# Two attention layers with mixtures of experts: query and key pieces written to DRAM once and repeated when read back

## The chip, the cores and the metric

The kernel runs on one core of a Trainium2 chip. The metric is the device time in microseconds of one execution, median over the runs; lower is better. The five engines are TensorE (PE in the profile), VectorE (DVE), ScalarE (ACT), GpSimd (POOL) and SyncE (SP), which issues DMAs. Sixteen DMA engines move the data.

## The reference

The input x has 16 sequences of 256 tokens of width 128. Two layers follow one another, each of the form x + attention(layernorm(x)) + experts(layernorm(x)).

- Layer 0: 16 heads of width 8, `scores = clip(q @ k.T / sqrt(8), -10, 10)`, a causal mask, softmax, times v, output product. Beside it a top-1 router sends each token to one of 8 experts with a capacity of 512.
- Layer 1: attention over 38 fixed offsets behind each token (0 to 32, 48, 64, 96, 128, 192) with a bias for each offset and head, a sigmoid gate on the result, output product. Beside it top-2 routing over 8 experts with a hidden width of 512, and a shared expert.

All inputs and the output are float32.

## The kernel before

Scores are matrix products in bfloat16 that must be nearly as exact as float32. So each query and key is cut into three bfloat16 pieces: a high part, a middle part and a low part. A score is the sum of six products of pieces (high*low, high*high, high*middle, low*high, middle*middle, middle*high), and all six come from one matrix product whose contraction runs over 48 rows: 6 terms x 8 numbers of a head. The tiles `qs` and `ks` hold for each half h2 of the heads (rows 0 to 47 and 64 to 111) these 48 rows: for queries high, high, high, low, middle, middle; for keys low, high, middle, high, middle, high. Each row is 8 KB long: 8 pairs of heads x 512 tokens, bfloat16.

The work goes in steps of 512 tokens (two sequences), 8 steps for each layer. In step s:

- PE's `project` (L1484) makes queries and keys of step s + 2; ACT's `project` (L1242) writes their high parts into `parts` (128 partitions x 3 pieces x 512 tokens), first the query's, then the key's. DVE's `split` (L667) makes the rest, POOL's `low` (L476) the middle and the low part (L479, L481), first the query's, then the key's.
- In `parts` the 64 partitions of a half are 8 numbers x 8 pairs. The matrix products want the 8 numbers on partitions and the pairs side by side. SyncE makes this turn through DRAM: `spread` (L297) writes the pieces to `scr_q` and `scr_k`, and `load` (L312) reads 48 rows for each half back into `qs` and `ks`. Both tensors and both tiles are there twice, for even and odd steps.
- In the version before, `spread` writes each piece as many times as it stands in the 48 rows: a DMA for each piece and half (L304), 12 for a step, with the repeats made by a stride of 0 on the source side. `load` then is one DMA of 48 rows x 8 KB for each half and tensor (L321), 4 for a step.

SyncE is one queue, in order. In layer 0 a step's order there is (L362): `spread(s + 2)`, at its end a wait until all writes of it have landed (L310); `load(s + 2)`, which waits until all scores of step s are made (L315); in the first two steps a fill of DRAM slots for the experts with x (L347, 2,048 rows of 512 B each), in the first two also the loads of bias tables (L334). In layer 1 (L386) it is `spread(s + 2)`, the copies of the row maxima of the next two sequences (`load_maxima`, L323, L329), `load(s + 2)`, and in the first two steps a fill of 3,072 rows. A copy of maxima reads 24 partitions of `mT` and writes 3 partitions x 8 pairs x 256 tokens of `qs`; it waits for ACT's turn of the maxima (L1388).

Who waits for these: PE's first score or rank product of a step waits for the loads (`qk_in`, L1545 and L1752). In layer 1 each sequence's first score waits for its maxima (`m_in`, L1741). ACT's `project` of the next step waits until the writes have landed (L1244), since `parts` is there once.

Of the kernel before, what the change touches and what calls it, by code (L numbers as in the profile page):

```python
# [13 lines left out]
BF16 = mybir.dt.bfloat16  # L14
# [5 lines left out]
P = 128  # L20
B, T, D = 16, 256, 128
H, DK = 16, 8
# [3 lines left out]
SC = ST * P  # L26
# [2 lines left out]
TERMS = 6  # L29


PLACES = {"q": ((0, 3, 1), (4, 2, 1), (3, 1, 1)), "k": ((1, 3, 2), (2, 2, 2), (0, 1, 1))}
HROWS = 48
EPS = 1e-5
SCALE = DK ** -0.5
# [2 lines left out]
BLK = 64  # L38
NB = T // BLK
PAIRS = H // 2  # L40
# [24 lines left out]
def build(nc, x, wqkv0, wout0, wg0, w_exp0, b_exp0, wqkv1, bqkv1, wout1, bout1, wgate1, bgate1, pos_bias,  # L65
          gate_w, gate_b, w1, b1, w2, b2, ws1, bs1, ws2, bs2, out):

    scr_q = nc.dram_tensor("scr_q", (2, P, PAIRS * SC), BF16, kind="Internal").ap()
    scr_k = nc.dram_tensor("scr_k", (2, P, PAIRS * SC), BF16, kind="Internal").ap()
    scr_line = nc.dram_tensor("scr_line", (2, H, LINE), F32, kind="Internal").ap()  # L70
    x_slots = nc.dram_tensor("x_slots", (BLOCKS * SLOTS, D), F32, kind="Internal").ap()
    y_slots0 = nc.dram_tensor("y_slots0", (B * T, D), F32, kind="Internal").ap()
# [2 lines left out]
    with ctx:  # L75
        def sb(name, shape, dt=F32):
            return ctx.enter_context(nc.sbuf_tensor(name, shape, dt))

        def sem(name):
            return ctx.enter_context(nc.semaphore(name))  # L80
# [27 lines left out]
        at, block_bufs = 2 * TW, {}  # L108
# [58 lines left out]
        parts = {}  # L167
# [3 lines left out]
        qs = [sb(f"qs{u}", [P, PAIRS, SC], BF16) for u in range(2)]  # L171
        ks = [sb(f"ks{u}", [P, PAIRS, SC], BF16) for u in range(2)]
# [20 lines left out]
        hi_done, rest_done, mid_done, lo_done = sem("hi_done"), sem("rest_done"), sem("mid_done"), sem("lo_done")  # L193
        v_out, logits_out = sem("v_out"), sem("logits_out")
        scratch_in = sem("scratch_in")
        qk_in = [sem(f"qk_in{u}") for u in range(2)]
# [70 lines left out]
        def _(sp):  # L267
# [28 lines left out]

            def spread(step):  # L297

                for w, scr, n in (("q", scr_q, 0), ("k", scr_k, 1)):
                    for i, (done, count) in enumerate(((hi_done, 2 * step + n + 1), (mid_done, 2 * step + n + 1), (lo_done, 2 * step + n + 1))):  # L300
                        sp.wait_ge(done, count)
                        first, copies, stride = PLACES[w][i]
                        for h2 in range(2):
                            sp.dma_start(bass.AP(tensor=scr.tensor,  # L304
                                                 offset=scr.offset + (P * (step % 2) + BLK * h2 + DK * first) * PAIRS * SC,
                                                 ap=[[SC, BLK], [DK * stride * PAIRS * SC, copies], [1, SC]]),
                                         bass.AP(tensor=parts[w][:].tensor,
                                                 offset=parts[w][BLK * h2:BLK * (h2 + 1), i, :].offset,
                                                 ap=[[3 * SC, BLK], [0, copies], [1, SC]])).then_inc(scratch_in, 16)
                sp.wait_ge(scratch_in, 192 * (step + 1))  # L310

            def load(step):  # L312

                if step >= 2:
                    sp.wait_ge(scored, 2 * UNITS * (step - 1))  # L315
                else:
                    sp.wait_ge(consts, 5)
                for scr, to in ((scr_q, qs), (scr_k, ks)):
                    for h2 in range(2):
                        rows = slice(BLK * h2, BLK * h2 + HROWS)  # L320
                        sp.dma_start(to[step % 2][rows].rearrange("r a t -> r (a t)"), scr[step % 2, rows, :]).then_inc(qk_in[step % 2], 16)  # L321

            def load_maxima(m):  # L323

# [6 lines left out]
            def load_table(to, a, heads_at, done):  # L331

                for u, h2 in enumerate(heads_at):
                    sp.dma_start(to[BLK * u:BLK * (u + 1)],  # L334
                                 bass.AP(tensor=scr_line.tensor, offset=scr_line.offset + (a * H + h2) * LINE,
                                         ap=[[1, BLK], [2 * LINE, PAIRS], [1, T]])).then_inc(done, 16)

            spread(0)
            load(0)
            spread(1)  # L340
            load(1)

# [875 lines left out]
        def _(act):  # L1218
# [22 lines left out]

            def project(step, first):  # L1242
                if not first:
                    act.wait_ge(scratch_in, 192 * step)  # L1244
                act.wait_ge(q_ps, step + 1)
                if layer[0]:
                    act.activation(parts["q"][:, 0, :], psA[:], ACT.Identity, bias=bqkg[:, 0:1]).then_inc(hi_done, 1)
                else:
                    act.activation(parts["q"][:, 0, :], psA[:], ACT.Copy).then_inc(hi_done, 1)
                act.wait_ge(k_ps, step + 1)  # L1250
                if layer[0]:
                    act.activation(parts["k"][:, 0, :], psB[:], ACT.Identity, bias=bqkg[:, 1:2]).then_inc(hi_done, 1)
                else:
                    act.activation(parts["k"][:, 0, :], psB[:], ACT.Copy).then_inc(hi_done, 1)
# [215 lines left out]
        def _(pe):  # L1470
# [70 lines left out]
            def score(n, i):  # L1541

                c = UNITS * n + i
                if i == 0:
                    pe.wait_ge(qk_in[n // 2 % 2], 64 * (n // 4 + 1))  # L1545
                if c >= 2:
                    pe.wait_ge(exp_done, c - 1)
                score_unit(n, i, psS[c % 2], HROWS, scored)
# [199 lines left out]
            def rank(m, i):  # L1748

                n = m + B  # L1750
                if i == 0:
                    pe.wait_ge(qk_in[n // 2 % 2], 64 * (n // 4 + 1))  # L1752
                if m == 0 and i == 0:
                    pe.wait_ge(exp_done, UNITS * B)
                    pe.wait_ge(table_step, 7)
# [1 line left out]
                for w in range(2):  # L1757
# [7 lines left out]
                    for c, (p, b, at) in enumerate(cells):  # L1765
                        width = BLK * (b + 1)
                        for h2 in range(2):
                            r = BLK * h2
# [246 lines left out]
```

## Time and profile before

| | |
|---|---|
| median of 3 runs | 996.37 us (993.46 to 998.17) |
| profiled execution, whole | 997.4 us |
| profiled execution, span | 995.3 us |
| mean granted TensorE clock | 0.828 of full speed |
| PE / DVE / ACT / POOL busy | 72% / 60% / 36% / 32% |
| DMA | 114.98 MB, mean 116 GB/s |

The span is what the profiler sees between the first and the last instruction; the whole execution is a little longer. A share of busy time is a mean over stages: start (0 to 44 us), layer 0 (to about 305), layer 1's attention (to about 716), and the expert blocks of layer 1 behind it.

### The profile page before, as it was taken

To read this page: it belongs to the slowest core of one execution; us is meant where nothing else is said; L and a number is where in the kernel's file an instruction comes from. 1 tells how busy PE (TensorE), PEld (TensorE's weight loads), DVE (VectorE), ACT (ScalarE), POOL (GpSimd) and SP (SyncE) were. 2 spreads that over 40 slices of the span, in tenths; PEclk is the share of its full clock that TensorE was granted. 3 is DMA by queue.
4 is the path that set the end of the run, shared out by engine and by line. 5 is a ranking of instruction groups with operands and counts; after the bars stand their busy time and mean duration, and the time that the engine had idled before them with its cause. 6 is when DMAs were issued, how large, how long until landed. Compare 5 with 4: busy or idle time off the path is not lost.

```text
span 995.3 us, 21770 instructions
## 1 busy us (share of the span) xinstructions
PE 713.3 (72%) x8338; PEld 514.4 (52%) x8338; DVE 594.3 (60%) x1467; ACT 359.6 (36%) x596; POOL 321.9 (32%) x322
## 2 busy tenths in 40 slices
PE   2457547528765677777976767787589999999960
PEld 1235335416642345554654545565358888887640
DVE  3269989807682578887878798889512222221432
ACT  2357426405533043343342424232324333343320
POOL 5233558833154231301010105775000000003775
PEclk8568869959975587777788878788789999999995
DMA  7849927557316631707151416331116666661222
GB/s 194 177 104 211 215 62 172 135 119 170 87 49 128 149 82 33 183 18 176 23 110 36 96 22 133 87 85 45 55 37 192 192 185 191 188 198 54 85 74 72
DMA packets 102781, 114.98 MB, mean 116 GB/s; under 512 B 11998, under 2 KB 89292, under 8 KB 99532
## 3 DMA queue, kind: packets, MB, share of 16 engines
q1 hardware_dynamic: 95276, 97.05, 40.7%
q0 software_dynamic: 7424, 16.79, 5.9%
q8 instruction: 57, 0.93, 0.4%
q14 instruction: 24, 0.20, 0.1%
HBM read 72.47 MB, written 46.18 MB: 119 GB/s over the span
## 4 chain that ended last, share of the span: by engine, by line
PE 28%; DVE 27%; POOL 14%; issue 10%; DMA 10%; ACT 5%; SPq 5%; DVEq 0%; POOLq 0%; ACTq 0%
DVE wide_all L953 6%; POOL tables L628 6%; DMA tables<-in_L_ffn_w 5%; PE psS L1535 4%; PE psN L1964 4%; POOL x_slots L524 4%; DVE wide_all L686 3%; DVE granules L961 3%; PE psS L1769 3%; PE psN L1570 2%; ACT XN L1238 2%; PE psS L1775 2%; DMA qs<-mT 2%; PE psA L1487 2%; SPq L402 1%
## 5 line engine op out<-in xcount | busy, mean ns | idle before, releaser
L1394 ACT ACTIVATE wide_all<-wide_all 128x1024 f32<-128x1024 f32 x80 | 84.5, 1057 | 203.9 <-DVE wide_all L953 192.5
L1535 PE MATMUL psS<-qs,ks 48*64 48x256 bf16 (+7 forms) x2048 | 118.7, 259 | 38.4 <-DVE wide_all L953 28.2
L686 DVE SCALAR_TENSOR_TENSOR wide_all<-wide_all,cap 128x1024 f32<-128x1024 f32 x80 | 110.0, 1391 | 57.9 <-ACT wide_all L1283 57.6
L1535 PEld LDWEIGHTS psS<-qs,ks 48*64 48x64 bf16 (+1 forms) x2048 | 95.6, 120 | 82.7 <-DVE wide_all L953 35.6
L628 POOL DMA_INDIRECT tables<-y_slots,slots_at x64 | 61.4, 959 | 236.4 <-DMA y_slots<-tables 217.2
L961 DVE TENSOR_REDUCE granules<-psS 128x8 f32<-128x512 f32 x160 | 105.9, 685 | 24.5 <-PE psS L1775 23.2
L1570 PE MATMUL psN<-wide_all,vals 128*32 128x192 f32 (+3 forms) x2048 | 106.4, 345 | 13.9 <-DVE wide_all L686 10.4
L1769 PE MATMUL psS<-ks,qs 48*64 48x128 bf16 (+3 forms) x1024 | 74.9, 265 | 48.7 <-DVE granules L961 43.0
L1283 ACT ACTIVATE wide_all<-psS 128x1024 f32<-128x1024 f32 x80 | 80.9, 1022 | 59.8 <-PE psS L1535 58.6
L953 DVE TENSOR_TENSOR wide_all<-psS,tables 128x512 f32<-128x512 f32 (+2 forms) x192 | 86.3, 505 | 26.3 <-PE psS L1535 26.2
L1457 ACT ACTIVATE wide_all<-psS,tables 128x256 f32<-128x256 f32 x160 | 62.8, 474 | 107.0 <-PE psS L1954 54.1
L1570 PEld LDWEIGHTS psN<-wide_all,vals 128*32 128x32 f32 x2048 | 61.5, 122 | 47.2 <-issue 12.2
L479 POOL CAST q_parts<-q_rest 128x512 bf16<-128x512 f32 x16 | 10.7, 667 | 230.9 <-DVE q_rest L672 185.7
L1769 PEld LDWEIGHTS psS<-ks,qs 48*64 48x64 bf16 x1024 | 46.2, 121 | 72.7 <-DVE granules L961 40.3
L1964 PE MATMUL psN<-tables,wide_all 128*128 128x128 f32 x640 | 79.2, 277 | 0.0
L1954 PE MATMUL psS<-tables 128*128 128x256 f32 x320 | 75.6, 380 | 0.9 <-DVE tables L1149 0.9
L1964 PEld LDWEIGHTS psN<-tables,wide_all 128*128 128x128 f32 x640 | 74.5, 192 | 1.2
L605 POOL DMA_INDIRECT x_slots<-XN,slots_at x64 | 61.5, 961 | 19.4 <-issue 19.4
L1954 PEld LDWEIGHTS psS<-tables 128*128 128x128 f32 x320 | 57.8, 190 | 7.4 <-DVE tables L1149 1.2
L1775 PE MATMUL psS<-tables,two_ident 128*64 128x256 bf16 (+2 forms) x768 | 57.8, 263 | 0.0
L1162 DVE COPY tables<-psN 128x256 f32<-128x256 f32 x40 | 17.0, 424 | 58.8 <-PE psN L1964 58.8
L474 POOL TENSOR_TENSOR rstd<-var_eps,minus_half 128x4 f32<-128x4 f32 x16 | 19.5, 1221 | 98.4 <-DVE var_eps L649 98.3
(239 smaller groups left out, 1072.7 us busy)
## 6 DMA issues: line engine op xcount, KB each, us to landing
tables<-in_L_ffn_w SPq DMA_DIRECT2D x80, 256.0 KB, 2.9
qs<-scr_q SPq DMA_DIRECT2D x32, 384.0 KB, 6.2
ks<-scr_k SPq DMA_DIRECT2D x32, 384.0 KB, 9.5
scr_q<-q_parts SPq DMA_DIRECT2D x32, 192.0 KB
scr_k<-k_parts SPq DMA_DIRECT2D x32, 192.0 KB
tables<-x_slots SPq DMA_DIRECT2D x40, 128.0 KB, 2.2
y_slots<-tables SPq DMA_DIRECT2D x40, 128.0 KB, 2.9
scr_q<-q_parts SPq DMA_DIRECT2D x32, 128.0 KB
```

Source lines behind the costliest of these rows:

```text
L628: pool.indirect_dma_start(picked[:, t, k, :], None, y_slots, bass.IndirectOffsetOnAxis(ap=slots_at[:, k, t:t + 1], axis=0))\
L686: dve.scalar_tensor_tensor(out=to, in0=to, scalar=CLIP_LO, in1=top, op0=ALU.max, op1=ALU.min).then_inc(clipped, 1)
L953: last = dve.tensor_tensor(to[:, :, at:at + width], psS[1][:, :, at:at + width], key_table[:, p0:p0 + 3:2, 0:width], ALU.add)
L961: dve.tensor_reduce(out=granules[:, 16 * i + 8 * w:16 * i + 8 * (w + 1)], in_=psS[0][:, w, :].rearrange("p (g c) -> p g c", c=BLK), axis=A ...
L1283: act.activation(probs[i].rearrange("p (a c) -> p a c", a=2), psS[(UNITS * n + i) % 2][:], ACT.Exp, scale=SCALE).then_inc(exp_done, 1)
L1394: act.activation(probs[i], probs[i], ACT.Exp).then_inc(exp_done, 1)
L1535: last = pe.matmul(ps[r:r + BLK, w, at:at + width], kb[r:r + rows, p, t0 + BLK * b:t0 + BLK * (b + 1)], qb[r:r + rows, p, t0 + BLK * b:t0 ...
L1570: last = pe.matmul(psN[u][VW * g:VW * (g + 1), to:to + width], vals[n % VB][:, b, p, :], probs[i][:, from_:from_ + width], start=(k == 0 a ...
L1769: pe.matmul(psS[0][r:r + BLK, w, at:at + width], qb[r:r + HROWS, p, t0 + BLK * b:t0 + BLK * (b + 1)], kb[r:r + HROWS, p, t0:t0 + width], s ...
L1775: last = pe.matmul(psS[0][BLK * h2:BLK * (h2 + 1), w, at:at + width], two_ident[:], query_parts[:, h2, p, T - width:T], start=False, stop= ...
L1954: pe.matmul(psS[u][:, c // 2, c % 2 * SLOTS:(c % 2 + 1) * SLOTS], block_bufs["w1", u][:, c * P:(c + 1) * P], block_bufs["xT", u], start=Tr ...
L1964: last = pe.matmul(psN[u][:, t * D:(t + 1) * D], wide[u][:, c * SLOTS + t * P:c * SLOTS + (t + 1) * P], block_bufs["w2", u][:, c * D:(c + ...
```

## The change

Each piece is written to DRAM once, for both halves in one DMA: 6 write DMAs for a step. The scratch tensors now hold 3 pieces x 8 rows for each half. The repeats are made when the pieces are read: three DMAs for each half and tensor (12 for a step), each for a run of places in the 48 rows: for queries the high part three times, low and middle part once as one run, the middle part once; for keys the low part, then high and middle part twice as one repeated run, then the high part. Where a run is repeated, the source pattern has the copies outermost, with stride 0. The order of the writes is query high, key high, query middle, query low, key middle, key low. The counts of the waits follow.

```diff
-PLACES = {"q": ((0, 3, 1), (4, 2, 1), (3, 1, 1)), "k": ((1, 3, 2), (2, 2, 2), (0, 1, 1))}
+KEPT = {"q": (0, 2, 1), "k": (1, 2, 0)}
+RUNS = {"q": ((0, 0, 1, 3), (3, 1, 2, 1), (5, 2, 1, 1)), "k": ((0, 0, 1, 1), (1, 1, 2, 2), (5, 1, 1, 1))}
...
-    scr_q = nc.dram_tensor("scr_q", (2, P, PAIRS * SC), BF16, kind="Internal").ap()
+    scr_q = nc.dram_tensor("scr_q", (2, 2, 3, DK, PAIRS * SC), BF16, kind="Internal").ap()
...
             def spread(step):
 
-                for w, scr, n in (("q", scr_q, 0), ("k", scr_k, 1)):
-                    for i, (done, count) in enumerate(((hi_done, 2 * step + n + 1), (mid_done, 2 * step + n + 1), (lo_done, 2 * step + n + 1))):
-                        sp.wait_ge(done, count)
-                        first, copies, stride = PLACES[w][i]
-                        for h2 in range(2):
-                            sp.dma_start(bass.AP(tensor=scr.tensor,
-                                                 offset=scr.offset + (P * (step % 2) + BLK * h2 + DK * first) * PAIRS * SC,
-                                                 ap=[[SC, BLK], [DK * stride * PAIRS * SC, copies], [1, SC]]),
-                                         bass.AP(tensor=parts[w][:].tensor,
-                                                 offset=parts[w][BLK * h2:BLK * (h2 + 1), i, :].offset,
-                                                 ap=[[3 * SC, BLK], [0, copies], [1, SC]])).then_inc(scratch_in, 16)
-                sp.wait_ge(scratch_in, 192 * (step + 1))
+                for n, i in ((0, 0), (1, 0), (0, 1), (0, 2), (1, 1), (1, 2)):
+                    w, scr, done = "qk"[n], (scr_q, scr_k)[n], (hi_done, mid_done, lo_done)[i]
+                    sp.wait_ge(done, 2 * step + n + 1)
+                    sp.dma_start(scr[step % 2, :, KEPT[w][i]].rearrange("h d (a t) -> h (d a) t", a=PAIRS),
+                                 parts[w][:, i, :]).then_inc(scratch_in, 16)
+                sp.wait_ge(scratch_in, 96 * (step + 1))
...
-                for scr, to in ((scr_q, qs), (scr_k, ks)):
+                for w, scr, to in (("q", scr_q, qs), ("k", scr_k, ks)):
                     for h2 in range(2):
-                        rows = slice(BLK * h2, BLK * h2 + HROWS)
-                        sp.dma_start(to[step % 2][rows].rearrange("r a t -> r (a t)"), scr[step % 2, rows, :]).then_inc(qk_in[step % 2], 16)
+                        for place, part, length, copies in RUNS[w]:
+                            at, rows = BLK * h2 + DK * place, DK * length * copies
+                            from_ = scr[step % 2, h2, part]
+                            sp.dma_start(to[step % 2][at:at + rows].rearrange("r a t -> r (a t)"),
+                                         bass.AP(tensor=from_.tensor, offset=from_.offset,
+                                                 ap=[[0, copies], [PAIRS * SC, DK * length], [1, PAIRS * SC]])).then_inc(qk_in[step % 2], 16)
...
-                    act.wait_ge(scratch_in, 192 * step)
+                    act.wait_ge(scratch_in, 96 * step)
...
-                    pe.wait_ge(qk_in[n // 2 % 2], 64 * (n // 4 + 1))
+                    pe.wait_ge(qk_in[n // 2 % 2], 192 * (n // 4 + 1))
```

## Rows read from the trace of the kernel before

**Rows 1.** The page: busy time by engine, and the chain that ended last.
```profile
PE 713.3 (72%) x8338; PEld 514.4 (52%) x8338; DVE 594.3 (60%) x1467; ACT 359.6 (36%) x596; POOL 321.9 (32%) x322
...
PE 28%; DVE 27%; POOL 14%; issue 10%; DMA 10%; ACT 5%; SPq 5%; DVEq 0%; POOLq 0%; ACTq 0%
DVE wide_all L953 6%; POOL tables L628 6%; DMA tables<-in_L_ffn_w 5%; PE psS L1535 4%; PE psN L1964 4%; POOL x_slots L524 4%; DVE wide_all L686 3%; DVE granules L961 3%; PE psS L1769 3%; PE psN L1570 2%; ACT XN L1238 2%; PE psS L1775 2%; DMA qs<-mT 2%; PE psA L1487 2%; SPq L402 1%
```

**Rows 2.** Waits of SyncE's queue, whole span: us in total, times, longest.
```profile
SPq L321 <- DMA scr_k<-k_parts: 10.4, 7, 2.0
```

**Rows 3.** Timeline at the start: start us, us, instruction, [idle before <-releaser].
```profile
15.11 4.37 SPq L304 DMA_DIRECT2D scr_q<-q_parts  x6
19.53 3.87 SPq L304 DMA_DIRECT2D scr_k<-k_parts  x6
...
24.87 0.80 SPq L321 DMA_DIRECT2D qs<-scr_q  x2
...
43.98 1.06 PE L1535 MATMUL psS<-qs,ks 48*64 48x256 bf16 x12 [1.14 <-ACT bqkg L1315]
```

**Rows 4.** Timeline at the change of layer.
```profile
304.85 0.69 ACT L1247 ACTIVATE q_parts<-psA,bqkg 128x512 bf16<-128x512 f32 x1 [1.47 <-PE psA L1487]
...
308.86 1.15 POOL L481 TENSOR_TENSOR k_parts<-k_rest,k_parts 128x512 bf16<-128x512 f32 x1
...
309.58 3.87 SPq L304 DMA_DIRECT2D scr_k<-k_parts  x6
...
314.93 0.77 SPq L321 DMA_DIRECT2D qs<-scr_q  x2
...
327.69 0.64 PE L1769 MATMUL psS<-ks,qs 48*64 48x256 bf16 x6 [5.72 <-issue]
...
348.05 1.73 SPq L329 DMA_DIRECT2D qs<-mT  x2
```

**Rows 5.** Timeline of the first two steps of layer 1.
```profile
356.62 5.89 SPq L304 DMA_DIRECT2D scr_q<-q_parts  x6
...
371.94 1.57 SPq L329 DMA_DIRECT2D qs<-mT  x2
...
394.76 0.88 SPq L321 DMA_DIRECT2D qs<-scr_q  x2
...
422.83 1.61 SPq L329 DMA_DIRECT2D qs<-mT  x2
...
425.94 0.63 PE L1535 MATMUL psS<-qs,ks 51*64 51x256 bf16 x12 [0.37 <-DMA qs<-mT]
```

**Rows 6.** Windows: us, busy of PE, PEld, DVE, ACT, POOL; clock, DMA share, GB/s.
```profile
446.01:446.27 0.26, 0.00 (x0) 0.00 (x0) 0.00 (x0) 0.26 (x2) 0.00 (x0) 1.00 0.18 47
...
100.00:103.00 3.00, 1.60 (x40) 1.08 (x40) 2.90 (x6) 2.15 (x5) 2.87 (x2) 1.00 1.01 347
26.57:26.87 0.30, 0.00 (x0) 0.00 (x0) 0.00 (x0) 0.00 (x0) 0.30 (x1) 0.50 1.68 382
317.00:326.00 9.00, 4.28 (x7) 1.27 (x5) 1.50 (x2) 1.97 (x3) 4.75 (x6) 0.69 1.01 155
```

**Rows 7.** DMA issues: count, KB each, median us to landing.
```profile
qs<-scr_q SPq DMA_DIRECT2D x32, 384.0 KB, 6.2
ks<-scr_k SPq DMA_DIRECT2D x32, 384.0 KB, 9.5
...
tables<-scr_line SPq DMA_DIRECT2D x6, 512.0 KB, 10.4
x_slots<-in_L_attn_x SPq DMA_DIRECT2D x2, 1536.0 KB, 14.2
```

**Rows 8.** Window of layer 0's last ten exponentials, L1283 alone: ACT busy, clock, share.
```profile
269.00:305.00 36.00, 10.02 (x10) 0.76 0.13 38
```

**Rows 9.** The chain, two of its pieces: start us, us, what.
```profile
206.21 8.25 DMA x_slots<-XN,slots_at
...
372.75 2.24 DMA qs<-mT
```

More of the change, by code:

```diff
@@ L66, in build @@
           gate_w, gate_b, w1, b1, w2, b2, ws1, bs1, ws2, bs2, out):
-    scr_q = nc.dram_tensor("scr_q", (2, P, PAIRS * SC), BF16, kind="Internal").ap()
-    scr_k = nc.dram_tensor("scr_k", (2, P, PAIRS * SC), BF16, kind="Internal").ap()
+    scr_q = nc.dram_tensor("scr_q", (2, 2, 3, DK, PAIRS * SC), BF16, kind="Internal").ap()
+    scr_k = nc.dram_tensor("scr_k", (2, 2, 3, DK, PAIRS * SC), BF16, kind="Internal").ap()
     scr_line = nc.dram_tensor("scr_line", (2, H, LINE), F32, kind="Internal").ap()
@@ L1751, in rank @@
                 if i == 0:
-                    pe.wait_ge(qk_in[n // 2 % 2], 64 * (n // 4 + 1))
+                    pe.wait_ge(qk_in[n // 2 % 2], 192 * (n // 4 + 1))
                 if m == 0 and i == 0:
```

## The prediction

> **What bounds the kernel now.** I read the page's table of busy time first, then the chain that ended last. No engine is full [rows 1], and the chain by engine is shared by PE, DVE and POOL; DMA has 10% of it, and by line most of that is weights of the last stage and the small copies of the maxima [rows 1]. So the round trip of queries and keys through DRAM is nearly hidden today. The next view is SyncE's own waits, since one queue issues all of this: of the round trip itself only the wait ahead of L321, for the last write, shows: 7 times, 10.4 us in all [rows 2]. What the reader must see is how much room there is before it shows. Three places tell. At the start the first score runs at 43.98 us, released by ACT, after loads issued at 24.87 [rows 3]. At the change of layer the first rank product, at 327.69 us, comes behind loads issued at 314.93 [rows 4]. In the second layer the score behind a step's first copy of maxima waits 0.37 us for that copy's landing [rows 5]: no slack behind it. And the copy stands on SyncE's queue behind the step's writes and SyncE's wait for them (L310), 28.1 us after the loads of the step before were issued (394.76 to 422.83).
>
> **What is removed and added.** Bytes first. A step wrote 6 pieces x 128 rows x 1 KB for queries and as many for keys, 1.5 MB in 12 DMAs; it will write 0.75 MB in 6. It read 1.5 MB in 4 DMAs of 48 rows x 8 KB; it reads the same bytes in 12 DMAs, 3 for each half and tensor. On SyncE 12 issues of writes go at about 0.65 us each (3.87 us for six [rows 3]) and 6 stay: 3.9 us less. Eight more loads at 0.40 us [rows 3] are 3.2 us more. On issue alone the edit is even. High parts first costs nothing: the key's high part is ACT's next product after the query's.
>
> The question is how the new DMAs spread over the 16 engines. Before, each destination or source counted 64 rows or 48 outermost, and the trains filled all engines: DMA share 1.01 in windows of either [rows 6]. One DMA of before is narrow: the copy of maxima at L329, whose destination counts 3 rows outermost and whose source counts 24. Its packets have a window to themselves: 0.26 us, share 0.18, 47 GB/s [rows 6]. Three of sixteen engines are 0.1875. 12 KB over 0.26 us is 47 GB/s. So a DMA whose slowest dimension counts 3 ran on 3 engines. The new forms are of that kind: the write's DRAM side counts h = 2 outermost (against 128 partitions); the load of the query's high part counts 3 copies of 8 rows (against 24); the key's middle run 2 copies of 16 rows (against 32); single pieces count 8 rows.
>
> The Trainium skill, "DMA: Bandwidth & Descriptors", section "Why a DMA increments its semaphore by 16 and not by 1", states this as a rule: the number of engines is the largest up to 16 that divides both sides' slowest dimension, and on this kind of queue it is the lowest-numbered engines each time. Its section "Rules for kernel authors" names a leading zero-stride broadcast as a case. By that rule, the trace agrees with 3 for the maxima; no view here shows which three.
>
> I take 2 engines for each write, 3 and 2 for the two repeated loads, 8 for single pieces, 16 for the run of two, always from the same first engine (the costliest reading; that they lie apart is a rival), so that two engines carry:
> - Writes of a step: 6 x 64 KB = 393,216 B each.
> - Loads of a step, in 8 KB rows: query half 8+1+1, key half 1+16+1, both halves 56 rows = 458,752 B each, against 12 rows each before.
>
> Prices of one engine. Writes at full width moved 347 GB/s at share 1.01 [rows 6]: 21.7 GB/s per engine, so the six writes take 18.1 us. Loads at full width held 155 GB/s at share 1.01, 9.7 GB/s per engine; at the start of a train, ahead of the crowd, they moved 382 GB/s, 23.9 per engine [rows 6]. Two engines alone are nearest to the uncrowded row: 19.2 us. The crowded row gives 47.3 us, kept for the slow rival. By the skill's figure of about 27 GiB/s per engine (same page, "Specifications") a load would be about 15.8 us, an estimate; no window here shows it.
>
> A round (pieces ready, written, waited for, loaded) is then 18.1 us, 1.5 us from last write issue to load issue (309.58 + 3.87 to 314.93 [rows 4]), 1.7 us from load issue to the train's first packets (24.87 to 26.57 [rows 3, 6]), 19.2 us: **40.5 us**. Writes of the next step queue behind the load on the same two engines, so rounds don't overlap.
>
> **The sum, against the profiled execution's 997.4 us.**
> - Layer 0. First load lands at 15.1 + 2.0 (lead of the first write, taken as a load's plus 0.3) + 18.1 + 1.5 + 1.7 + 19.2 + 1.0 = 58.6 us; seven more rounds make 342.1. The tables' loads (6 x 512 KB) and two 1 MB fills (2,048 rows of 512 B) between them [rows 7] are 320 KB per engine, 15.1 us more at the writes' price: 357.2. Then the last step's ten exponentials and what follows, 269.0 to 304.85 [rows 4, 8], 35.9 us: layer 1's first high part at 393.1 against 304.85, **+88.2**. The steps were 32.6 us on average ((304.85 - 43.98) / 8), below 40.5: the round takes over as the bound. POOL's wait at 206 to 214 [rows 9] moves inside it.
> - Change of layer. From that high part to the first maxima landed: 2.0 and two rounds, 83, and 1 more for the maxima queued behind the second load = 84.0; before, 348.05 + 2.2 (the landing of such a copy [rows 9]) - 304.85 = 45.4. **+38.6**.
> - Layer 1. In the step with no load ahead of its writes, 356.62 + 2.0 + 18.1 + 1.5 = 378.2 against 371.94 [rows 5]: +6.3. In the next five, load issue to maxima issue is 1.7 + 19.2 + 18.1 + 1.5 = 40.5 against 28.1 (394.76 to 422.83): 5 x 12.4 = 62. The two 1.5 MB fills [rows 7] sit in the same queue, 96 KB per engine, 4.5 us each: 9. **+77.3**. Maxima are in the score's path with 0.37 us of wait, so nothing hides this. The last two steps write nothing.
>
> Sum 204.1; 997.4 + 204.1 = 1201.5, called **1200 us**. The profile's time is 1.0 us above the median of the three runs, which does not matter here. The last 280 us (expert blocks) don't touch these lines: 0.
>
> What could make this less: the three-engine and eight-engine pieces let their engines go on to the next DMA early, and steps catch up while a round is short; I allow a third of the 204 us: 1130. What more: a load price between the two rows, 28 us a load over 15 rounds, +132: 1335. That is the forecast's own range.
>
> **Rivals.**
> - *Narrow on one side only.* The lowering could split 128 partitions evenly with the 2 x 64 form, or the traces' unseen choice of engines could rotate, so that narrow DMAs lie beside each other. Loads narrow alone: round 27 us, under the steps; what is left is the first load (+3), the change of layer (+6), two short steps (+8): 1014. Writes narrow alone: 31 us; start and change of layer +30, layer 1 +3.4 x 6 = +20, some 10 in layer 0: 1057. For it: that the page shows no engine numbers. Against: the maxima copy's two sides also counted differently (3 and 24), and it took 3.
> - *Every DMA at full width, not slower.* Then half the written bytes and six fewer issues count. At the change of layer POOL ends the key's low part at 310.01 [rows 4]; the last write would be issued at 310.7 and not 313.45, and the load 2.7 us sooner; the rank product follows it. POOL's 8.25 us wait for its scatters [rows 9], if it lies beside a step's load, shrinks by the same. 5 us off: 992. It decides if the outermost count does not set the width; the share of 0.18 speaks against.
> - *Crowded price on two engines.* If 9.7 GB/s is an engine's own pace for 8 KB rows, a load takes 47.3 us: +28.1 x 15 rounds: 1620. Against it: 23.9 GB/s per engine in the first 0.3 us of a train.
>
> **Chances.** Forecast 0.66; one side only 0.17; full width 0.11; crowded price 0.06. A measurement of this kernel tells about 0.5%, 5 us, from no change. Faster by more: half of the full-width case, 0.05. Within: the other half and a bit of the next, 0.07. Slower: 0.88. The range runs from 1010, which takes in one side only, to 1340; what is outside is the full-width case, the crowded price and some tail. The likeliest case's own range is 1130 to 1335.
>
> **What would show each step.** In windows of writes or loads the DMA share would fall from 1.0 to 0.12 to 0.2, at about 45 to 50 GB/s. The landing of the query loads would go from 6.2 us to 10 or more, of the key loads from 9.5 [rows 7] to 20. SyncE's wait for its last write ahead of L321 would grow from 10 us to over 100 in all; PE's waits for DMA (qs<-scr, qs<-mT), now a few tenths each [rows 5], would be microseconds each. First score at about 58 us; first score of layer 1 some 127 us later than now; the expert blocks unchanged in length. Wrong if the share stays near 1 in those windows (full width), if the writes' windows alone are full (loads only), or if two engines move well under 40 GB/s together (crowded price).

## The result: 1241 us against 996, slower by a quarter

| | before | after |
|---|---|---|
| median | 996.01 us (4 runs, 993.46 to 998.17) | 1240.96 us (4 runs, 1240.65 to 1244.0) |
| ratio | | 1.2467, 95% interval 1.2432 to 1.2503 |
| span of the profiled execution | 995.3 us | 1238.6 us |
| DMA | 114.98 MB | 102.38 MB |
| mean granted TensorE clock | 0.828 | 0.772 |

Ratios are of executions in the fast state alone; one of the four of `maxima_act` (1191.17 us) and one of the kernel before (1010.36 us) lay over 1.5% above the fastest of their kernel and are left out, from the time given for `maxima_act` too.

12.6 MB less were moved and it took 243 us more of span. The page of the changed kernel, busy time by engine and the chain that ended last, against [rows 1]:

```profile
PE 762.3 (62%) x8338; PEld 543.3 (44%) x8338; DVE 597.7 (48%) x1467; ACT 358.3 (29%) x596; POOL 314.9 (25%) x322
...
SPq 35%; DMA 25%; PE 17%; DVE 9%; POOL 7%; issue 6%; ACT 1%; DVEq 0%; POOLq 0%; ACTq 0%
SPq L303 24%; DMA scr_k<-k_parts 14%; SPq L318 5%; POOL tables L627 5%; DMA tables<-in_L_ffn_w 4%; PE psN L1963 3%; DMA ks<-scr_k 3%; DMA qs<-mT 3%; PE psS L1534 3%; DVE wide_all L952 2%; PE psN L1569 2%; PE psS L1768 2%; SPq L282 2%; PE psS L1774 2%; DVE granules L960 1%
```

The chain was shared by PE, DVE and POOL before. Now SyncE's queue and the DMAs hold 60% of it, where they held 15%, and the longest pieces are the round trip's: the writes (L303), their landing, the loads (L318). Every engine has as many instructions as before and more idle time; PE alone is busy markedly longer (49 us, at a lower clock).

Windows of the changed kernel in one step of layer 1, SyncE alone (its busy column is empty, so the columns are us, clock, DMA share, GB/s). The first seven lie in a load, the rest in the writes behind it:

```profile
684.50:687.50 3.00, 1.00 0.74 145
687.50:690.50 3.00, 1.00 0.48 93
690.50:693.50 3.00, 1.00 0.22 82
693.50:696.50 3.00, 1.00 0.16 63
696.50:699.50 3.00, 0.53 0.12 52
699.50:702.50 3.00, 0.50 0.13 52
702.50:705.50 3.00, 0.84 0.12 47
706.00:709.00 3.00, 1.00 0.16 54
709.00:712.00 3.00, 1.00 0.14 48
...
715.00:718.00 3.00, 0.50 0.14 48
718.00:721.80 3.80, 0.50 0.13 47
```

Two engines of sixteen are 0.125. The load starts on many engines (the run of 16 rows, the single pieces) and after 12 us only two are left, which by the prediction's working are those with the key's repeated run. The writes stand at 0.13 to 0.16 for 16 us, at 47 to 54 GB/s, where a train of before stood at 1.01 and 347 [rows 6].

SyncE's timeline, one issue of layer 0 and a step of layer 1 (start us, us, instruction), against the loads at 394.76 and the maxima at 422.83 [rows 5]:

```profile
132.50 18.31 SPq L303 DMA_DIRECT2D scr_k<-k_parts  x1
...
550.05 3.20 SPq L318 DMA_DIRECT2D qs<-scr_q  x6
553.29 3.02 SPq L318 DMA_DIRECT2D ks<-scr_k  x6
556.35 0.62 SPq L346 DMA_DIRECT2D x_slots<-in_L_attn_x  x1
560.95 0.58 SPq L303 DMA_DIRECT2D scr_q<-q_parts  x1
561.75 7.66 SPq L303 DMA_DIRECT2D scr_k<-k_parts  x1
569.45 10.26 SPq L303 DMA_DIRECT2D scr_q<-q_parts  x2
579.76 5.63 SPq L303 DMA_DIRECT2D scr_k<-k_parts  x2
593.36 1.54 SPq L328 DMA_DIRECT2D qs<-mT  x2
```

From load issue to maxima issue 43.3 us, where it was 28.1. Single issues of a write last 7.66 us here and 18.31 us in layer 0: behind a train that is still on its way the first issue goes through (560.95, 0.58 us) and the next is held. Where this ends on PE (timeline; the first score, the first score of layer 1, the score behind the maxima above), against 43.98 [rows 3] and 425.94 [rows 5]:

```profile
58.71 1.06 PE L1534 MATMUL psS<-qs,ks 48*64 48x256 bf16 x12 [13.06 <-DMA ks<-scr_k]
...
500.93 1.06 PE L1534 MATMUL psS<-qs,ks 51*64 51x256 bf16 x12 [17.18 <-DMA qs<-mT]
...
596.39 0.95 PE L1534 MATMUL psS<-qs,ks 51*64 51x256 bf16 x8 [15.17 <-DMA qs<-mT]
```

And in sum, PE's and SyncE's waits over the whole span (us in total, times, longest), against [rows 2]:

```profile
PE psS L1534 <- DMA qs<-mT: 91.6, 8, 17.2
PE psS L1534 <- DMA ks<-scr_k: 83.4, 8, 17.5
...
SPq L318 <- DMA scr_k<-k_parts: 74.8, 9, 9.6
SPq L328 <- DMA scr_k<-k_parts: 44.8, 6, 8.9
```

The first of these waits was, in the kernel before:

```profile
PE psS L1535 <- DMA qs<-mT: 5.0, 8, 1.5
```

The length of each stage, from the profiled executions (first score; layer 1's first high part on ACT; first score of layer 1; last output product of the attention into `psA`; end), with the kernels of the experiments below. Each row is one execution: `order_only` and `column_loads`, which take as long as the kernel before, differ from it by up to 5 us in a stage, so a difference of that size between two rows can be chance.

| kernel | to first score | layer 0 | change of layer | layer 1 | rest |
|---|---|---|---|---|---|
| before | 44.0 | 260.8 | 48.1 | 360.2 | 282.2 |
| after | 58.7 | 354.9 | 87.3 | 456.2 | 281.5 |
| writes_wide | 47.9 | 275.8 | 60.5 | 379.7 | 278.3 |
| loads_wide | 53.2 | 313.5 | 73.6 | 425.3 | 278.0 |
| both_wide | 44.0 | 275.1 | 56.2 | 363.8 | 277.2 |
| q_writes_narrow | 46.7 | 283.9 | 59.8 | 384.2 | 281.4 |
| split_loads | 45.4 | 279.1 | 54.6 | 366.2 | 278.3 |
| rows16_loads | 43.8 | 266.6 | 50.4 | 360.3 | 280.5 |
| order_only | 43.7 | 259.2 | 48.2 | 364.0 | 277.4 |
| column_loads | 43.5 | 256.5 | 47.5 | 365.2 | 280.8 |
| one_load | 44.0 | 255.4 | 45.0 | 366.1 | 279.2 |
| one_load_act | 44.1 | 256.3 | 46.2 | 398.9 | 282.5 |
| maxima_act | 56.8 | 351.9 | 78.1 | 416.1 | 278.7 |

### The profile page after: what moved, and what is told of

Its sections match the earlier page's. It is cut to its first block, busy times and chain, and to the rows that moved or that the text cites. A ratio compares the mean times of both kernels' runs of the same rounds, so it can differ in the third digit from the quotient of the medians.

```text
span 1238.6 us, 21802 instructions
## 1 busy us (share of the span) xinstructions
PE 762.3 (62%) x8338; PEld 543.3 (44%) x8338; DVE 597.7 (48%) x1467; ACT 358.3 (29%) x596; POOL 314.9 (25%) x322
## 2 busy tenths in 40 slices
DMA packets 88029, 102.38 MB, mean 83 GB/s; under 512 B 9534, under 2 KB 74540, under 8 KB 84780
## 4 chain that ended last, share of the span: by engine, by line
SPq 35%; DMA 25%; PE 17%; DVE 9%; POOL 7%; issue 6%; ACT 1%; DVEq 0%; POOLq 0%; ACTq 0%
SPq L303 24%; DMA scr_k<-k_parts 14%; SPq L318 5%; POOL tables L627 5%; DMA tables<-in_L_ffn_w 4%; PE psN L1963 3%; DMA ks<-scr_k 3%; DMA qs<-mT 3%; PE psS L1534 3%; DVE wide_all L952 2%; PE psN L1569 2%; PE psS L1768 2%; SPq L282 2%; PE psS L1774 2%; DVE granules L960 1%
## 5 line engine op out<-in xcount | busy, mean ns | idle before, releaser
L1534 PE MATMUL psS<-qs,ks 48*64 48x256 bf16 (+7 forms) x2048 | 133.2, 281 | 206.6 <-DMA qs<-mT 91.6
L1534 PEld LDWEIGHTS psS<-qs,ks 48*64 48x64 bf16 (+1 forms) x2048 | 106.9, 132 | 256.8 <-DMA qs<-mT 94.3
L1393 ACT ACTIVATE wide_all<-wide_all 128x1024 f32<-128x1024 f32 x80 | 84.5, 1057 | 314.5 <-DVE wide_all L952 302.3
L685 DVE SCALAR_TENSOR_TENSOR wide_all<-wide_all,cap 128x1024 f32<-128x1024 f32 x80 | 106.8, 1347 | 122.8 <-ACT wide_all L1282 121.8
L1569 PE MATMUL psN<-wide_all,vals 128*32 128x192 f32 (+3 forms) x2048 | 119.7, 378 | 12.2 <-DVE wide_all L685 7.8
L1768 PE MATMUL psS<-ks,qs 48*64 48x128 bf16 (+3 forms) x1024 | 80.8, 281 | 72.9 <-DVE granules L960 40.6
L1456 ACT ACTIVATE wide_all<-psS,tables 128x256 f32<-128x256 f32 x160 | 62.8, 474 | 108.8 <-DVE tables L1155 54.7
L1768 PEld LDWEIGHTS psS<-ks,qs 48*64 48x64 bf16 x1024 | 49.0, 128 | 101.8 <-issue 52.6
L1569 PEld LDWEIGHTS psN<-wide_all,vals 128*32 128x32 f32 x2048 | 67.3, 133 | 51.0 <-issue 17.2
L604 POOL DMA_INDIRECT x_slots<-XN,slots_at x64 | 61.4, 960 | 19.4 <-issue 19.4
L1774 PE MATMUL psS<-tables,two_ident 128*64 128x256 bf16 (+2 forms) x768 | 62.5, 280 | 0.0
L473 POOL TENSOR_TENSOR rstd<-var_eps,minus_half 128x4 f32<-128x4 f32 x16 | 19.4, 1212 | 148.5 <-DVE var_eps L648 148.5
L1578 PE MATMUL psB<-wT,heads 128*128 128x128 f32 x64 | 17.4, 418 | 61.5 <-DVE k_rest L674 55.8
```

What stands on the lines that cost most here:

```text
L685: dve.scalar_tensor_tensor(out=to, in0=to, scalar=CLIP_LO, in1=top, op0=ALU.max, op1=ALU.min).then_inc(clipped, 1)
L1393: act.activation(probs[i], probs[i], ACT.Exp).then_inc(exp_done, 1)
L1534: last = pe.matmul(ps[r:r + BLK, w, at:at + width], kb[r:r + rows, p, t0 + BLK * b:t0 + BLK * (b + 1)], qb[r:r + rows, p, t0 + BLK * b:t0 ...
L1569: last = pe.matmul(psN[u][VW * g:VW * (g + 1), to:to + width], vals[n % VB][:, b, p, :], probs[i][:, from_:from_ + width], start=(k == 0 a ...
L1768: pe.matmul(psS[0][r:r + BLK, w, at:at + width], qb[r:r + HROWS, p, t0 + BLK * b:t0 + BLK * (b + 1)], kb[r:r + HROWS, p, t0:t0 + width], s ...
L1774: last = pe.matmul(psS[0][BLK * h2:BLK * (h2 + 1), w, at:at + width], two_ident[:], query_parts[:, h2, p, T - width:T], start=False, stop= ...
```

## The experiments

The code cuts leave out the names of new semaphores and the counts of the waits, which follow the number of DMAs.

**Undoing the narrow forms, one side and both.** `writes_wide`, with one DMA for a half and so 64 rows outermost:

```diff
-                    sp.dma_start(scr[step % 2, :, KEPT[w][i]].rearrange("h d (a t) -> h (d a) t", a=PAIRS),
-                                 parts[w][:, i, :]).then_inc(scratch_in, 16)
+                    for h2 in range(2):
+                        sp.dma_start(scr[step % 2, h2, KEPT[w][i]].rearrange("d (a t) -> (d a) t", a=PAIRS),
+                                     parts[w][BLK * h2:BLK * (h2 + 1), i, :]).then_inc(scratch_in, 16)
```

> The changed kernel, but each piece is written by two DMAs, one for a half (64 rows outermost, not 2 x 64); the loads stay as changed. Theory A (the outermost count sets how many DMA engines a DMA uses, and two engines carry all narrow ones): the writes of a step take about 5 us instead of 17, the loads still 21. Round 29 us, under layer 0's mean step of 32.6; what stays is the first load (+3 against the kernel before), short steps of layer 0 (+15), the change of layer (+13), layer 1 (+5): about 1030 us, range 1010 to 1070. DMA share in the write trains near 1. Rival B (the loss is due to the repeated reads or to the number of load DMAs, not to the writes): no less than 1200 us, since the loads are untouched.

Measured: 1044.19 us, ratio to before 1.0509 (1.046 to 1.0557). An edit that touches only the writes takes away 197 of the 245 us, so rival B is out. Layer 1, 96 us too long after the change, is 20 too long here.

`loads_wide`, with each repeated run loaded once for each copy:

```diff
-RUNS = {"q": ((0, 0, 1, 3), (3, 1, 2, 1), (5, 2, 1, 1)), "k": ((0, 0, 1, 1), (1, 1, 2, 2), (5, 1, 1, 1))}
+RUNS = {"q": ((0, 0, 1), (1, 0, 1), (2, 0, 1), (3, 1, 2), (5, 2, 1)), "k": ((0, 0, 1), (1, 1, 2), (3, 1, 2), (5, 1, 1))}
...
-                                                 ap=[[0, copies], [PAIRS * SC, DK * length], [1, PAIRS * SC]])).then_inc(qk_in[step % 2], 16)
+                                                 ap=[[PAIRS * SC, DK * length], [1, PAIRS * SC]])).then_inc(qk_in[step % 2], 16)
```

> The changed kernel, but each repeated run is loaded once for each copy, by a DMA of its own (8 or 16 rows outermost, 18 load DMAs for a step and not 12); the writes stay as changed, 2 x 64. Theory A: load trains fall from 21 to 7 to 9 us (18 rows of 8 KB on each of eight engines), write trains stay at 17. Round 28 us; layer 1 gets 4 us a step and the first and the change of layer some 25 together: about 1045 us, range 1020 to 1080. Rival B (the number of load DMAs and SyncE's issue time cost): six more issues of 0.5 us a step make it slower than the changed kernel, above 1241 us.

Measured: 1143.96 us, 1.1508 (1.1451 to 1.1566). In the right direction against rival B (97 us less than the changed kernel with six more issues a step), but outside the range. The windows of this kernel, a write train and the load train behind it (us, busy of the engines, clock, share, GB/s), show which price was wrong:

```profile
630.50:646.50 16.00, 7.62 (x132) 5.59 (x128) 5.75 (x12) 3.38 (x5) 0.00 (x0) 0.82 0.14 49
674.10:690.70 16.60, 10.90 (x130) 6.55 (x130) 12.31 (x24) 4.90 (x6) 3.53 (x4) 0.90 0.66 94
```

The writes are as expected. The load, expected in 7 to 9 us, takes 16.6: DMAs of 8 and 16 rows move 94 GB/s together at a share of 0.66, where two engines alone moved 52.

`both_wide` joins both edits:

> Both edits: pieces still written once and repeated when read, all DMAs with 8 or more rows outermost. Theory A: the whole loss goes; half the written bytes are saved: about 992 us, range 984 to 1002. Rival B (writing once and reading back repeatedly is itself slow, whatever the form): well over 1050 us.

Measured: 1015.38 us, 1.0202 (1.0167 to 1.0238). Of the 245 us all but 19 are gone, so the two narrow forms are what made the change slow. Over this kernel narrow loads alone cost 29 us (writes_wide), narrow writes alone 129 (loads_wide) and both 226, more than the sum, so a part of either alone is hidden. But the 992 us that were expected aren't there.

**Why both_wide stays 2% behind.** `split_loads` is the kernel before with its writes untouched and its loads cut into the same 18 DMAs:

```diff
-                for scr, to in ((scr_q, qs), (scr_k, ks)):
+                for scr, to, runs in ((scr_q, qs, (8, 8, 8, 16, 8)), (scr_k, ks, (8, 16, 16, 8))):
                     for h2 in range(2):
-                        rows = slice(BLK * h2, BLK * h2 + HROWS)
-                        sp.dma_start(to[step % 2][rows].rearrange("r a t -> r (a t)"), scr[step % 2, rows, :]).then_inc(qk_in[step % 2], 16)
+                        at = BLK * h2
+                        for n_rows in runs:
+                            rows = slice(at, at + n_rows)
+                            at += n_rows
+                            sp.dma_start(to[step % 2][rows].rearrange("r a t -> r (a t)"), scr[step % 2, rows, :]).then_inc(qk_in[step % 2], 16)
```

> The kernel before (writes with their repeats, two DMAs a piece) with its 48-row loads cut into the runs of both_wide: 8, 8, 8, 16, 8 rows for queries and 8, 16, 16, 8 for keys, 18 DMAs a step. The kernel both_wide came out 2.0% slower than before, with load trains of 14.5 to 20 us in place of 9.2 to 11.1. Theory A (the form of the loads alone does that: DMAs of 8 rows keep to 8 engines and to 8 neighbouring partitions): about 1015 us, range 1008 to 1022, trains of 15 to 18 us. Rival B (reading the same DRAM rows several times, or the pieces written once, does it): 996 us and trains of 10.

Measured: 1020.61 us, 1.0262 (1.0221 to 1.0302). Without any piece written once or read twice the loss is there in full, so the form of the loads does it. What writing once saves comes to the 5 us between this and both_wide, and as the two intervals overlap, it may be nothing.

`column_loads` cuts each 48-row load into four of 2 KB rows:

```diff
-                        sp.dma_start(to[step % 2][rows].rearrange("r a t -> r (a t)"), scr[step % 2, rows, :]).then_inc(qk_in[step % 2], 16)
+                        for a in range(0, PAIRS, 2):
+                            sp.dma_start(to[step % 2][rows, a:a + 2].rearrange("r a t -> r (a t)"),
+                                         scr[step % 2, rows, a * SC:(a + 2) * SC]).then_inc(qk_in[step % 2], 16)
```

> The kernel before with each 48-row load cut into four by columns (2 KB rows), 16 DMAs a step, all 48 rows outermost. Theory A (width and not the number of issues): load trains stay near 10 us, 996 to 1000 us. Rival C (12 more issues at 0.4 us on SyncE's queue are what costs in both_wide): 1010 us or more.

Measured: 994.44 us, 0.9987 (0.9961 to 1.0014). Twelve more issues a step cost nothing that can be measured; rival C is out.

`rows16_loads` is split_loads with runs of (16, 16, 16) for both:

> The kernel before with each 48-row load cut into three of 16 rows, 12 DMAs a step, each on all 16 engines (one row each). It tells apart two readings of split_loads (trains of 15 to 18 us) and one_load (6.4 to 9.2 us at 17% more bytes). Theory A2 (rows on neighbouring SBUF partitions hold one another up, and the fewer neighbouring partitions are written at a time the slower): trains of 12 to 15 us, between 48 and 8 rows, 1003 to 1014 us. Rival F (only the number of engines counts: 8-row loads are slow since they use 8 of 16): trains stay at 10 us, 994 to 998 us.

Measured: 1005.42 us, 1.007 (1.0041 to 1.01). All 16 engines are in use and it is still slower than with 48 rows. So the number of engines is not all. And `one_load` goes the other way, rows 0 to 111 in one DMA, with the 16 rows between the halves filled once with constants:

```diff
+            for scr in (scr_q, scr_k):
+                for u in range(2):
+                    sp.dma_start(scr[u, HROWS:BLK, :], ks[0][HROWS:BLK].rearrange("r a t -> r (a t)")).then_inc(ones_in, 16)
+            sp.wait_ge(ones_in, 64)
...
-                    for h2 in range(2):
-                        rows = slice(BLK * h2, BLK * h2 + HROWS)
-                        sp.dma_start(to[step % 2][rows].rearrange("r a t -> r (a t)"), scr[step % 2, rows, :]).then_inc(qk_in[step % 2], 16)
+                    rows = slice(0, BLK + HROWS)
+                    sp.dma_start(to[step % 2][rows].rearrange("r a t -> r (a t)"), scr[step % 2, rows, :]).then_inc(qk_in[step % 2], 16)
```

> The kernel before with one load for queries and one for keys, rows 0 to 111 (both halves and the 16 rows between, which DRAM holds as copies of the constant rows), 17% more bytes in 2 DMAs a step. Theory A2 (what holds a full-width load at 160 GB/s is that its rows lie on 48 neighbouring partitions): trains of 6 to 8 us, 990 to 994 us. Rival D (a load is held by its bytes): trains of 11 to 12 us, 997 to 1000 us.

Measured: 990.31 us, 0.9953 (0.9928 to 0.9978): faster than before, by about half a per cent, with 17% more bytes in each load. A window in a load train of each, in the same step of layer 1, for both_wide (8 and 16 rows), rows16_loads, the kernel before (48 rows) and one_load (112 rows), each from its own trace:

```profile
569.20:585.80 16.60, 9.64 (x136) 6.16 (x138) 13.85 (x27) 4.90 (x6) 3.53 (x4) 0.94 0.74 113
```
```profile
603.00:615.00 12.00, 9.50 (x138) 5.85 (x130) 8.91 (x17) 4.90 (x6) 0.98 (x2) 1.00 1.01 144
```
```profile
595.80:605.30 9.50, 8.70 (x118) 5.33 (x118) 6.45 (x13) 3.84 (x5) 0.00 (x0) 1.00 0.91 151
```
```profile
589.80:596.30 6.50, 5.04 (x38) 2.70 (x38) 3.23 (x7) 0.66 (x1) 0.00 (x0) 0.50 0.91 277
```

With all 16 engines in use, at shares of 0.91 to 1.01, 144 to 151 GB/s go into 16 or 48 neighbouring partitions and 277 into 112 (each with what other DMAs moved in the window). So the number of engines does not settle the rate of a load; how many neighbouring rows one DMA covers does, and not the number of DMAs, as column_loads shows. That these rows hold one another up where they land, in SBUF, is argued and not shown: each of these kernels also reads as many neighbouring rows of DRAM as it writes partitions, and no run changes one side alone. The Trainium skill, "SBUF — State Buffer", section "Door 1: The DMA port swizzle (why `[64,N]` ≈ `[32,N]`)", has a mechanism for the landing side: what counts is how many of SBUF's 16 DMA ports the partitions reach, 4 neighbours share one, and by its table 8 rows reach 2 ports, 16 reach 4, 48 of one half reach 8, and 112 over both halves all 16. The traces agree with that order, and with the step from one half to both above all (151 to 277 GB/s), hardly with the step from 16 rows to 48, which doubles the ports (144 to 151). They don't agree with a fixed rate, as 16 rows at a time reached 144 GB/s, over the 109 that 4 of 16 shares of its 435 GB/s would make (an estimate from that page).

**Whether the cost is the sum on two engines.** `q_writes_narrow` is both_wide with three of six writes in the narrow form, the query's:

> The kernel both_wide (1015 us) with only the query's three writes in the narrow form, 2 x 64 outermost; the key's stay wide. loads_wide, with all six narrow, was at 1144. Theory A (two engines carry all narrow writes one after another, 2.75 us each, and the sum counts only from where it passes the time in which the pieces become ready): write trains near 9 to 10 us in place of 17, mostly hidden: 1020 to 1045 us. Rival G (each narrow write costs its share): halfway, about 1080 us.

Measured: 1057.99 us, 1.0594 (1.0549 to 1.0638), 43 us over both_wide, where six narrow writes cost 129. That is a third and not half, so below proportion, as theory A has it, but 13 us over its upper end. The write trains are 9.3 to 13 us long in its trace, where 9 to 10 were expected; what was wrong above all is "mostly hidden". By the stages 20 of the 43 us sit in layer 1, where any time that the writes end later goes straight into the wait for the maxima, now behind loads of 16 us. Between the two expectations this one lies nearer to A and is not settled.

**Whether it is SyncE's order or the engines.** `maxima_act` leaves the changed kernel as it is but lets ACT issue the copies of maxima:

```diff
-            load_maxima(0)
...
-                load_maxima(n + 1 - B)
-                if not last:
-                    load_maxima(n + 2 - B)
...
+                act.wait_ge(negT_done, m + 1)
+                n = m + B
+                for h2 in range(2):
+                    at = BLK * h2 + HROWS
+                    act.dma_start(qs[n // 2 % 2][at:at + 3, :, n % 2 * T:(n % 2 + 1) * T], mT[:, h2, :]).then_inc(m_in, 16)
```

> The changed kernel, but the copies of maxima are issued by ACT right behind its turn of them, and no longer by SyncE behind its wait for the writes. Theory A (layer 1 is late because the copy stands behind SyncE's wait for the writes, and the round itself, 40 us, is shorter than layer 1's steps of 46 to 51): layer 1 goes back to near its length of before, 70 to 90 us less than the changed kernel's 1241: 1150 to 1170 us. Rival E (the copy runs on the first three DMA engines, which are full of writes and loads at that time, and waits there whoever issues it): 10 to 20 us less at most, about 1225 us.

Measured: 1183.78 us, 1.1853 (1.1759 to 1.1948): 57 us less than the changed kernel, between the two expectations. Layer 1 is 40 us shorter. PE's waits for the copies (whole span) fell from 91.6 us in 8 to

```profile
PE psS L1535 <- DMA qs<-mT: 43.6, 15, 8.6
```

So PE still waits for the copies' landing, which fits engines that are busy with other trains, but at most 8.6 us, and standing behind SyncE's wait was the larger part. How much ACT's own cost takes back shows `one_load_act`, the same edit on one_load:

> one_load (0.5% faster than before) with the copies of maxima issued by ACT behind its turn. In the kernel before PE waited 5 to 6 us in all for these copies. If that wait goes: 2 to 5 us less than one_load, 985 to 989 us. If ACT's two issues of 0.73 us a sequence delay its exponentials by as much: no change or up to 8 us more, 990 to 998.

Measured: 1027.93 us, 1.0297 (1.026 to 1.0334), 38 us slower than one_load and far outside what was expected; layer 1 alone is 33 us longer. ACT spends 1.5 us on the two issues of a sequence, behind the turn and ahead of an exponential that DVE and PE wait for, and PE's waits for the copies are 20.2 us in 12 there, where they were 5.0 in 8 in the kernel before and 4.6 in 5 in one_load. Its timeline around one pair of issues:

```profile
485.31 1.49 ACTq L1395 DMA_DIRECT2D qs<-mT  x2
...
486.85 1.06 ACT L1400 ACTIVATE wide_all<-wide_all 128x1024 f32<-128x1024 f32 x1 [1.57 <-issue]
...
488.30 0.63 PE L1541 MATMUL psS<-qs,ks 51*64 51x256 bf16 x12 [0.23 <-DMA qs<-mT]
```

Which of the two, the issues or the waits, makes the 33 us is not separated. If it costs as much in maxima_act, taking the copies out from behind SyncE's wait is worth some 73 us there (40 + 33) of the 96 that layer 1 had lost. That addition over two kernels is an argument, not a measurement.

**The order alone.** `order_only`:

```diff
-                for w, scr, n in (("q", scr_q, 0), ("k", scr_k, 1)):
...
+                for n, i in ((0, 0), (1, 0), (0, 1), (0, 2), (1, 1), (1, 2)):
```

> The kernel before with nothing but the new order of the writes: query high, key high, query middle, query low, key middle, key low, each as before in two DMAs with its repeats. Theory A: no change that shows, 996 us within 5: the last piece to come (key low) is last in both orders, and the key's high part goes 3 us sooner into a train that ends at the same time. Rival C (the order takes part in the loss, since SyncE stands at the query's middle part while key pieces are ready): 2 to 3 us a step slower, about 1020 us.

Measured: 995.2 us, 1.0004 (0.9982 to 1.0025). High parts first is free and worth nothing.

## Why the prediction held, and where its terms were off

**Width of the DMAs: right.** The copy of maxima, 3 rows outermost on 3 engines [rows 6], was the one DMA of before from which the new forms could be read, and the new forms came out at 0.12 to 0.16, where 0.12 to 0.2 had been said. That the narrow writes lie on the same two engines was taken and not known; six writes that take 16 us together at 0.13 to 0.16 fit it: pairs of engines that lie apart would have run beside each other, at a higher share and in less time.

**Prices: right within a tenth, at their best.** Writes: 47 to 48 GB/s on two engines are 24 per engine, against 21.7 taken, so 16.4 us and not 18.1. Loads: 52 GB/s are 26 per engine in the narrow part, against 23.9 taken; but the first 6 us run beside many engines, and the train in the windows above takes 21 us and not 19.2. The crowded price (9.7) as an engine's own pace, the last rival, is out.

**Stage by stage.**

| stage | forecast | measured |
|---|---|---|
| first score | 58.6 us | 58.7 |
| layer 1's first high part | +88.2 | 413.6 - 304.8 = +108.8 |
| change of layer | +38.6 | 87.3 - 48.1 = +39.2 |
| layer 1 | +77.3 | 456.2 - 360.2 = +96.0 |
| the rest | 0 | -0.7 |
| sum | +204.1 | +243.3 |

In all 1200 us were forecast and 1241 measured. The start and the change of layer agree within 1 us, in part by luck, as errors cancel in both. At the start the load was issued at 34.86, where 36.7 had been worked out, and took 23.9 us from there to the first score, where 21.9 had. At the change of layer the first score came 87.3 us after the high part, where 84.0 had been worked out; and for the kernel before the copy's landing was taken (45.4), while its first score came at 48.1, since PE was still at other work:

```profile
350.91 2.04 PE L1808 MATMUL psA<-XNT,wT 128*128 128x512 f32 x2
352.88 0.63 PE L1535 MATMUL psS<-qs,ks 51*64 51x256 bf16 x12
```

Two stages were sized too small.

*Layer 0, by 20.6 us.* The step is the round of 40.5 us. The loads of steps 0 to 7 were issued at 34.86, 74.75, 124.04, 172.80, 222.70, 264.78, 306.67 and 353.26 (SyncE's timeline): rounds of 39.9, 49.3, 48.8, 49.9, 42.1, 41.9 and 46.6 us, 318.4 in all, where 7 x 40.5 + 15.1 = 298.6 had been summed. The three that hold the tables and fills are 11.4 us longer than the sum has them, 15.1 included, the other four 8.5. What was missed is that the load trains here are longer. From a load's issue to the end of the write issue held behind it took 26.8, 22.9, 20.9, 20.8 and 24.4 us in the last five of these rounds, while 158, 144, 105, 95 and 114 GB/s moved; in five steps of layer 1 it took 19.0 to 19.6 us. Why is open. That other DMAs share the two busy engines is one reading, but their amount alone does not do it: beside two of the five loads of layer 1 a fill ran, 147 and 145 GB/s moved, and these loads took 19.4 and 19.6 us.

*Layer 1, by 18.7 us.* The step is "28.1 us against 40.5", with the fills' 9 us beside it. From load issue to maxima issue the changed kernel took 43.3, 42.9, 39.2, 39.0 and 41.2 us, 41.1 in the mean. Before's side was read from one step; all five are 28.1, 28.4, 23.5, 26.6 and 25.9, 26.5 in the mean. That is 14.6 us and not 12.4 for a step, 73.1 in five. But 62 + 9 = 71 had been forecast for them: in both kernels the fills lie inside the first two of these steps, which are only about 3 us longer than the others on either side. The step of before was read too long, as it held a fill, the fills were counted at 9 us though they add next to nothing, and the two errors cancel. The first step gave +3.9 and not +6.3 (506.69 to 525.88 against 356.62 to 371.94).

What was too small is what had been put at nothing: the stretches without a round. From maxima issue to the next load the five steps took 112.7 us before and 123.0 after, the first step 1.3 us more than before; the time ahead of the first step's writes grew by 2.0 us and that behind the last load by 5.3. With 73.1 and 3.9 these are 95.9 of the 96.0. In four of the five stretches hardly any DMA runs (share 0.01). One of these, before (first fence) and after (second), columns as in [rows 6]:

```profile
422.80:445.40 22.60, 18.76 (x290) 12.96 (x286) 21.24 (x61) 8.68 (x12) 1.05 (x1) 0.77 0.01 3
```
```profile
593.40:617.90 24.50, 19.09 (x232) 12.99 (x232) 18.31 (x56) 7.64 (x11) 1.05 (x1) 0.56 0.01 3
```

After the long wait for the maxima TensorE goes on in part at the lower of its two clocks (1.2 and 2.4 GHz): granted 0.53 to 0.65 in these five stretches, 0.75 to 0.86 before, and PE was busy 93.6 us in them against 88.9. That the clock is what made them longer is likely, and no run shows it; of their 10.3 us some 5 can be chance, as two rows of one speed differ by that in this stage.

**The rivals.** "Narrow on one side only" didn't happen, but its kernels were run: 1044 where 1014 had been worked out for narrow loads alone, and 1144 where 1057 for narrow writes alone. The second is far off, in the main since the wide loads of that kernel are DMAs of 8 and 16 rows that take 16.6 us a step, not the 9.4 us of before; the step that fails is "single pieces count 8 rows", priced as if each of their engines ran at the uncrowded rate. Narrow writes beside loads of 48 rows were not run, so the price of 1057 itself stays untested. The first is 30 us off: layer 0 and layer 1 are 15.0 and 19.5 us longer than before, where 8 had been allowed. "Every DMA at full width" was worked out at 992; both_wide came to 1015 by the same error about 8-row loads. Cost of issues (even) and of the order (nothing) were right, as column_loads and order_only show.

**By the Trainium skill's rule** on the number of engines ("DMA: Bandwidth & Descriptors", "Why a DMA increments its semaphore by 16 and not by 1") each write runs on 2 engines and the repeated loads on 3 and 2, the lowest-numbered ones. The traces agree on the number: 0.13 to 0.16 for writes with 2 outermost rows, 0.12 for the end of the load train, 0.18 for the maxima with 3 [rows 6]. Which engines they are no view shows; the length of the trains fits the same ones being used each time.

## What to carry to other kernels

Look at the outermost count of both sides of a DMA before its bytes: 2 outermost, be it two halves or two copies with stride 0, put 0.75 MB on two engines, and a saving of 12.6 MB cost 245 us. A long train on few engines isn't hidden by being off the path: it holds the queue that issues it, and whatever stands behind it there, here a 12 KB copy that PE needed. Then look at how many neighbouring rows a DMA covers: few at a time were slow here even at full width, and one DMA over both halves, with rows that nobody needs, beat four without them.

## What the runs showed that was not expected

- The rows of a load: 113, 144, 151 and 277 GB/s for loads of 8 and 16, 16, 48 and 112 neighbouring rows, in the windows above. It makes one_load the fastest kernel of this study, 990.31 us, 0.9953 of before.
- The issuing queue is held: an issue of a write lasted up to 18.31 us (at 132.50 in the changed kernel) while a load train and a fill were on their way, against about 0.6 when nothing is.
- A DMA issue on ACT cost about 0.75 us in the row above, and moving the 32 copies there made layer 1 33 us longer; on SyncE 12 more issues a step cost nothing that can be measured.
- TensorE's clock: 5.6 points of mean granted clock less over the span, and 49 us more of busy PE for the same instructions (713.3 to 762.3), though no more than the 10.3 us of the stretches above can be placed on the path.
